# Sixteen groups through a four-layer graph network: the rounds of the group loop written out straight on every engine and on the DMA queue

## What was changed

The five loops over rounds 2 to 15 (DMA queue, TensorE, ScalarE, VectorE, GpSimd) become Python loops, so each engine's program holds all the rounds one after the other, with constant counts and addresses. The order of the work on each engine, the buffers and the semaphores stay.

```diff
             load_rows(1)
-            with sp.Fori(2, GROUPS) as i:
-                load_rows(i)
-                store_rows(i - 2)
+            for g in range(2, GROUPS):
+                load_rows(g)
+                store_rows(g - 2)
...
             body(1, 0, None)
-            with pe.Fori(2, GROUPS) as i:
-                body(i, i - 1, i - 2)
+            for g in range(2, GROUPS):
+                body(g, g - 1, g - 2)
             body(None, GROUPS - 1, GROUPS - 2)
...
-            with act.Fori(2, GROUPS) as i:
-                body(i, i - 1, i - 2)
+            for g in range(2, GROUPS):
+                body(g, g - 1, g - 2)
...
-            with dve.Fori(2, GROUPS) as i:
-                body(i, i - 1, i - 2)
+            for g in range(2, GROUPS):
+                body(g, g - 1, g - 2)
...
-            with pool.Fori(2, GROUPS) as i:
-                body(i, i - 1, i - 2)
+            for g in range(2, GROUPS):
+                body(g, g - 1, g - 2)
```

## What the kernel has to compute

```python
h = jnp.maximum(_layernorm(x), 0.0); x = x + adj_norm @ (h @ W0) + b0           # layer 0
h = jnp.maximum(_layernorm(x), 0.0); q, k, v = h @ Wq.T, h @ Wk.T, h @ Wv.T      # layer 1
rel = adj.T * (q @ k.T);  x = x + (rel / norm(rel, axis=2)) @ v
h = jnp.maximum(_layernorm(x), 0.0); q, k, v = split(h @ w_qkv)                  # layer 2, 8 heads
o = softmax(mask(q @ k.T / 8)) @ v @ w_proj + b_proj;  x = x + o + layernorm(o) * gamma + beta
h = jnp.maximum(_layernorm(x), 0.0); q, k, v = h @ Wq + bq, h @ Wk + bk, h @ Wv + bv   # layer 3
x = x + softmax(mask(q @ k.T / 8)) @ v
```

## The kernel as it stood

| what | value |
|---|---|
| time, median of three runs | 2368.65 us |
| the profiled execution: span | 2368.3 us |
| TensorE matmuls busy | 2230.7 us, 94% |
| VectorE busy | 1674.8 us, 71% |
| ScalarE busy | 1018.8 us, 43% |
| GpSimd busy | 952.8 us, 40% |
| instruction queues q8 and q14 | 157 and 77 packets, 2.57 and 0.63 MB |
| chain that ended last | PE 66%, DVE 19%, issue 9%, ACT 4%, POOL 1% |

### One profiled run, no edit

One profiled execution on the slowest core, in us unless ns is written; L12 is line 12 of the kernel. 1 busy time (PEld: TensorE's weight loads), 2 busy tenths in 40 slices (PEclk: granted clock), 3 DMA queues, 4 the chain that ended last, 5 costly groups with the idle time before them and its releaser, 6 DMA issues.

```text
span 2368.3 us, 46182 instructions
## 1 busy us (share of the span) xinstructions
PE 2230.7 (94%) x16753; PEld 1232.3 (52%) x16753; DVE 1674.8 (71%) x2827; ACT 1018.8 (43%) x1649; POOL 952.8 (40%) x1438
## 2 busy tenths in 40 slices
PE   7899999999999999999999999999999999999977
PEld 4455555545555555555545555455555545555534
DVE  4686767767677776676867677776677867767765
ACT  3534434444444434444444344444444444344423
POOL 4253434425343353444434344253433434444332
PEclk9899999999999999999999999999999999999988
DMA  4200000000000100000000000100001000000000
GB/s 165 89 1 24 15 19 20 1 29 9 19 20 1 37 1 19 19 11 27 1 24 15 19 20 1 33 6 19 20 1 37 1 20 19 18 21 1 15 5 18
DMA packets 26410, 49.65 MB, mean 21 GB/s; under 512 B 3520, under 2 KB 3520, under 8 KB 26176
## 3 DMA queue, kind: packets, MB, share of 16 engines
q1 hardware_dynamic: 26176, 46.45, 6.0%
HBM read 29.66 MB, written 16.78 MB: 20 GB/s over the span
## 4 chain that ended last, share of the span: by engine, by line
PE 66%; DVE 19%; issue 9%; ACT 4%; POOL 1%; DVEq 0%; DMA 0%; SPq 0%; ACTq 0%; POOLq 0%
PE bank_p L272 39%; PE bank_b L272 14%; DVE pt_lo L1091 4%; PE bank_s L440 4%; DVE bn L957 4%; PE bank_b L330 2%; DVE q_lo L1049 2%; PE bank_b L374 2%; ACT pt_hi L730 2%; DVE work L1112 2%; DVE x_late L1116 2%; PE bank_w L448 1%; DVE ht_b_lo L971 1%; PE bank_w L413 1%; DVE ht_a_lo L971 1%
## 5 line engine op out<-in xcount | busy, mean ns | idle before, releaser
L1349 POOL TENSOR_SCALAR var_eps<-mean_var 128x1 f32<-128x1 f32 x320 | 78.1, 244 | 885.1 <-DVE mean_var L960 882.1
L272 PE MATMUL bank_p<-ht_a_hi,Q_hi 128*128 128x512 f16 x512 | 207.1, 404 | 48.4 <-issue 30.8
L1367 POOL TENSOR_TENSOR work<-work,row_max 128x512 f32<-128x512 f32 x128 | 133.4, 1042 | 193.9 <-DVE row_max L1078 193.7
L272 PE MATMUL bank_p<-ht_a_lo,Q_hi 128*128 128x512 f16 x512 | 205.9, 402 | 0.0
L272 PE MATMUL bank_p<-ht_a_hi,Q_lo 128*128 128x512 f16 x512 | 205.4, 401 | 0.0
L1091 DVE SCALAR_TENSOR_TENSOR pt_lo<-bank_w,pt_hi 64x512 f16<-64x512 f32 x256 | 176.3, 689 | 41.0 <-ACT pt_hi L730 37.2
L1352 POOL TENSOR_TENSOR rstd<-var_eps,neg_half 128x1 f32<-128x1 f32 x320 | 191.2, 598 | 26.6
L272 PE MATMUL bank_p<-ht_a_hi,K_hi 128*128 128x512 f16 x512 | 194.2, 379 | 4.8 <-DVE q_lo L1049 4.3
L272 PE MATMUL bank_p<-V_hi,ht_a_hi 128*128 128x512 f16 x512 | 194.1, 379 | 0.0
L272 PE MATMUL bank_p<-ht_a_lo,K_hi 128*128 128x512 f16 x512 | 194.0, 379 | 0.0
L272 PE MATMUL bank_p<-ht_a_hi,K_lo 128*128 128x512 f16 x512 | 194.0, 379 | 0.0
(11 more groups left out here) (171 smaller groups left out, 6030.0 us busy)
## 6 DMA issues: line engine op xcount, KB each, us to landing
x_in<-in_x_dram SPq DMA_DIRECT2D x64, 256.0 KB, 2.6
out_dram<-x_late SPq DMA_DIRECT2D x64, 256.0 KB, 2.0
x_mid<-in_L_gnn_weight_dram SPq DMA_DIRECT2D x1, 1024.0 KB, 7.5
x_late<-in_L_gnn_Wq_dram SPq DMA_DIRECT2D x1, 1024.0 KB, 10.8
work<-in_L_gnn_Wk_dram SPq DMA_DIRECT2D x1, 1024.0 KB, 13.0
x_mid<-in_L_gnn_Wv_dram SPq DMA_DIRECT2D x1, 1024.0 KB, 8.1
x_late<-in_L_gnn_w_qkv_dram SPq DMA_DIRECT2D x1, 1024.0 KB, 5.2
work<-in_L_gnn_w_qkv_dram SPq DMA_DIRECT2D x1, 1024.0 KB, 7.5
```

What stands on the lines that cost most here:

```text
L272: mm = pe.matmul(dst, lhs[a], rhs[b], start=(n == 0), stop=(n == 3 * len(pairs) - 1))
L1367: pool.tensor_tensor(heads, heads, row_max[:, t, :].unsqueeze(2).broadcast_to((P, H, N)), ALU.subtract).then_inc(sub_ready[L], 1)
```

## Expected

The prediction took TensorE to set the pace, busy 94% of the span. Removing 13 x 5.63 = 73 us of joint cost from 2368.65 us gave 2296 us, between 2276 and 2328.

## On the chip

Change in run time: -3.6%.

The changed kernel takes 2285.65 us (median of four runs, 2284.23 to 2287.87) against 2369.3 us before (now four runs): 83.65 us less, a ratio of 0.9644 with a 95% interval of 0.9629 to 0.9658. The forecast was 2296 us, between 2276 and 2328.

The account below looks back on a forecast made before the run.

Parts of the forecast that it names:

- TensorE sets the pace: Whole kernel: TensorE is busy 94% of the span, its matmuls back to back except at looped joints, idle 3.44 us there.
- cold start: Behind the idle gap at a looped joint: 12 matmuls take 4.81 us instead of 2.60, 2.21 us more.
- The gap is a gap for all: At the looped joint: the other engines wait for TensorE's late query, so its 3.44 us idle holds them too.
- no round gives it back: Rounds after a joint: the 5.63 us saved stays saved, since the round from 228.39 has full work and is shorter.
- The round from 228.39 to 366.37: Entry from round 1 into round 2, no jump back: 137.98 us against 143.61, so 13 x 5.63 = 73 us come off.
- The way to 2442 us: Inside the straight rounds: TensorE waits for instructions twice a round, adding 13 x 5.63 us; chance 0.04 for slower.

## Afterwards

### Why the prediction was right, and where 10 us more came from

The main cause of the gain is TensorE's jump back at the end of each of 13 rounds. With TensorE alone looped and everything else straight the kernel took 2361.1 us against 2285.65 us, 75.45 us or 5.80 us per jump; with two rounds per trip, and so 6 jumps, it took 2319.26 us, 5.6 us per jump.

- **TensorE sets the pace; at a looped joint it idles 3.44 us with its operands ready, and the 12 matmuls behind the gap run cold, 4.81 instead of 2.60 us.** Right. Waits of TensorE before the change (us in total, times, longest):

```profile
PE bank_p L272 <- issue: 30.8, 9, 4.6
PE bank_p L272 <- DVE pt_lo L1091: 13.8, 4, 3.6
```

  Over the 13 joints they add up to 44.6 us, 3.43 us each, and none of it is left. The cold start was sized a little too high: 4.81 us runs to the end of the last matmul and 2.60 us to the start of the next instruction. From start to start the 12 took 4.65 us at that joint and 4.71 on average over the 13, so the clock cost 2.11 us. That the gap and the cold start together came so near to the difference of two rounds (5.65 and 5.63) was in part luck. That the cold start comes from the idle time was shown by the straight kernel with TensorE held for 3.54 us at each joint: no jump, but 12 matmuls in 5.09 us at a granted clock of 0.50, and 2365.84 us in all.

- **The gap is a gap for all, and no round gives it back.** Right. The straight rounds take 137.23 us each against 143.61 us.

- **The round from 228.39 to 366.37, entered without a jump, is the changed form already, so the change is worth 13 x (143.61 - 137.98) = 73 us.** Right in mechanism and about 10 us too small in size: the 13 rounds gained 6.38 us each, 0.75 us more than that, which is 9.8 us. That round had been entered without a jump on any engine, so it left out all the jumps at once, TensorE's and VectorE's, as the forecast needed. But it was still a looped round, with counts worked out from registers, and 0.50 us of the 0.75 lay there: it took 137.98 us before and 137.48 us after. The other 0.25 us was not the loops': in the changed kernel too that round is longer than the 13 behind it, 137.48 against 137.23 us. The profiles agree closely on the 0.50 us: the round ahead of the first jump took 137.98 to 138.01 us where VectorE, ScalarE and GpSimd were looped, 137.67 us where VectorE was straight, and 137.47 or 137.48 us where only TensorE was looped or none. In the whole kernel it shows as TensorE's waits for VectorE. Waits of TensorE before the change (us in total, times, longest):

```profile
PE bank_b L272 <- DVE ht_b_lo L971: 6.3, 15, 1.6
PE bank_b L374 <- DVE k_lo L971: 5.8, 15, 0.5
PE bank_p L272 <- DVE q_lo L1049: 4.6, 15, 0.7
```

  and after:

```profile
PE bank_b L374 <- DVE k_lo L971: 2.2, 14, 0.2
PE bank_b L272 <- DVE ht_b_lo L971: 1.6, 1, 1.6
PE bank_p L272 <- DVE q_lo L1049: 1.3, 3, 0.7
```

  The first two of the waits before (`ht_b_lo` and `k_lo`) fall from 12.1 to 3.8 us. They are this part: with only TensorE looped they stand at 4.4 us, 7.7 us less than before, and that kernel was 7.6 us faster than before though TensorE kept its gap, which hides the other engines' jumps. The third (`q_lo`) follows the idle joint and no loop: it is 4.6 us with only TensorE looped, and 4.6 us again in the straight kernel with TensorE held. So a round's 6.38 us are 3.43 for the gap, 2.11 for the clock, about 0.6 for the other engines' loops (7.6 / 13) and about 0.25 for `q_lo`. The trace has 1428 register instructions on VectorE before and none after; that these are the cost and not something else in the loops is the likely reading, but no run took the register work away and left the loop.

- **What the forecast did not name: VectorE has a jump of its own behind TensorE's.** With TensorE alone straight the kernel took 2318.15 us, only 50.6 us less than before; VectorE then stood 1.47 to 1.77 us at each joint for its own loop. With VectorE straight as well it took 2289.63 us. The gains don't add up one by one: TensorE alone gives 50.6 us, the four others alone 7.6 us, all together 83.65 us, because the jumps lie side by side at the same joint and the longest hides the others. The sum was saved by taking the whole difference of two rounds instead of TensorE's gap alone.

- **The way to 2442 us: straight code is no longer at hand, and TensorE waits inside the rounds.** It didn't happen. After the change no wait of TensorE is put down to issue, and fewer instruction blocks are fetched (134 on q8 against 157), not more.

Why a jump costs 3.4 us was shown in part. The gap is the branch: the 13 that jump back take 3.35 to 4.74 us on TensorE, the last one 83 ns. The jump itself is cheap: in the looped kernel with a hint at the start of each round one joint passed in 0.26 us, with no instruction block moving in it; the branch took 0.45 us there. In the gap of each of the 13 jumps an instruction block of TensorE's queue moves; in the equally long gap of the kernel with TensorE held, and in the stretch of the same length at a straight joint, none does. The Trainium skill ("Runtime: NRT & Kernel Launch", section "Instruction fetch mechanics") says that instructions are prefetched in sequence only and that a taken branch to code outside the window waits for a DMA fetch; the traces agree with it. The Trainium skill's page "Advanced Engine Details and Errata" (section "Control Flow Timing") gives about 108 ns for a compare-and-branch; TensorE's last one, which leaves the loop, took 83 ns here, less than the page has it. It stays open why the same hint left gaps of 2.45 to 3.65 us at the other 12 joints and the kernel at 2363.07 us, and what goes on in the parts of the 3.4 us in which no block moves: as a rule 1.0 us before it starts, and 1.3 to 1.6 us from its end to the end of the branch.

### What to carry to other kernels

Look at the joint where a loop on the engines goes back to its start, and compare it with the entry into the loop, which has no jump: the difference of the two rounds is the price of the jump, the cold clock behind it and the knock-on delays together, without a model. Free all the engines that meet at the joint, since freeing only the slowest uncovers the next (50.6 of 83.65 us here), or put two rounds into a trip where the code gets too long, which left 6 jumps of 13 and took away 41.8 of TensorE's 75.45 us. The entry round still carries what the loops cost beside their jumps (0.50 us here), so it is a cautious stand-in for straight code.

### What the runs showed of the hardware

- A taken jump back over a round of TensorE's work left the engine empty for 3.33 to 3.43 us on average, and VectorE for 1.47 to 1.77 us where nothing hid it; on TensorE the branch instruction itself stood for 3.35 to 4.74 us and an instruction block moved during it. A jump in whose gap no block moved cost 0.26 us.
- Working out the counts from a register cost TensorE nothing that shows (137.23 us for a round with and without). The loops of the other engines cost 0.50 us in a round without a jump; that this is their register work was not shown.
- A gap of 3.54 us on TensorE with no jump in it is followed by 12 matmuls at the lower clock (granted 0.50), 5.09 us from start to start instead of 2.59. Behind the gaps of a jump, 2.45 to 4.61 us long, the same 12 took 3.94 to 5.10 us; behind the one of 0.26 us they took 2.60. So a short wait is dearer than it looks, by 6.17 us here for 3.54 us of idle time.
